# A two-layer decoder on eight cores: the first input transfers divided and put in another order

### What is the reference?

```python
x = _layernorm(x + _L0_attn_ref(x, Wq, bq, Wk, bk, Wv, bv))           # single head, rotary
x = _layernorm(x + _L0_xattn_ref(x, ctx_1024, ctx_1024, mask, ...))    # 16 heads over the context
x = _layernorm(x + _L0_ffn_ref(x, ...))    # single-head attention, then 8 experts of width 512
x = _layernorm(x + _L1_attn_ref(x, ...))
x = _layernorm(x + _L1_xattn_ref(x, ctx_1024, ...))
x = _layernorm(x + _L1_ffn_ref(x, ...))    # top 2 of 8 experts of width 256

# _L0_attn_ref, where every core begins:
q = hidden_states @ Wq.T + bq
k = hidden_states @ Wk.T + bk
v = hidden_states @ Wv.T + bv
q = q * t + rotate_every_two(q) * t        # t: table of sines and cosines
k = k * t + rotate_every_two(k) * t
probs = softmax(einsum('bsh,bth->bst', q, k) / 8)
out = einsum('bst,bth->bsh', probs, v)
```

### What was edited?

The first transfer of `head` takes only tile 0's input and the identity, as two pieces of 512 B in each partition (128 KB rather than 192 KB). The first transfer of `watt` takes only the query and key weights (128 KB rather than 256 KB). Then come the constants as before (93.5 KB), the value weights with their bias row (128 KB, semaphore `value_in`), and tile 1's input (64 KB, semaphore `x1_in`). Context, mask and the rest follow as before, behind five transfers rather than three. TensorE waits for `value_in` between the query and key matmuls and the value matmuls, and for `x1_in` before it transposes tile 1.

```diff
@@ sync engine
-            sp.dma_start(head[:, 0:H_FIRST], t["head"][:, 0:H_FIRST]).then_inc(head_in, 16)
-            at = slice(W_PARTS[0], W_PARTS[1])
-            sp.dma_start(watt[:, at], t["watt"][:, at]).then_inc(watt_in[0], 16)
+            sp.dma_start(head[:, 0:2 * TOKENS].rearrange("p (c k) -> p c k", k=TOKENS)[:, :, 0:P],
+                         t["head"][:, 0:2 * TOKENS].rearrange("p (c k) -> p c k", k=TOKENS)[:, :, 0:P]).then_inc(head_in, 16)
+            sp.dma_start(watt[:, 0:2 * D], t["watt"][:, 0:2 * D]).then_inc(watt_in[0], 16)
             sp.dma_start(head[:, H_FIRST:N_HEAD], t["head"][:, H_FIRST:N_HEAD]).then_inc(head2_in, 16)
+            at = slice(2 * D, W_PARTS[1])
+            sp.dma_start(watt[:, at], t["watt"][:, at]).then_inc(value_in, 16)
+            sp.dma_start(head[:, P:TOKENS], t["head"][:, P:TOKENS]).then_inc(x1_in, 16)
             sp.dma_start(cs[:].rearrange("p t d -> p (t d)"), t["ctx"]).then_inc(ctx_in, 16)
...
@@ TensorE, single(i, a), between the query and key matmuls and the value matmuls
                 if a:
                     pe.wait_ge(*act_w.after("wvo"))
+                else:
+                    pe.wait_ge(value_in, 16)
...
@@ TensorE, tile(i)
                 pe.wait_ge(head_in, 16)
+                if i:
+                    pe.wait_ge(x1_in, 16)
                 transpose(at_bank("x", i), xs[:, i]).then_inc(*pe_did[i].done("x0T"))
```

More of the change, by code:

```diff
@@ L296, in build @@
         head_in, head2_in, ctx_in = sem("head_in"), sem("head2_in"), sem("ctx_in")
+        value_in, x1_in = sem("value_in"), sem("x1_in")
         watt_in = [sem(f"watt_in{n}") for n in range(len(W_PARTS) - 1)]
```

### What did one profiled run look like?

The page is one execution under the profiler, slowest core; times in us unless marked ns, Lnnn a source line. Parts: engine busy times, 40 slices in busy tenths (PEclk is TensorE's granted clock), DMA queues, the critical chain, the costliest instruction groups (busy, mean ns, idle before and its releaser), DMA issues.

```text
span 119.1 us, 3598 instructions; the slowest of 8 cores (116.4 to 119.1 us)
## 1 busy us (share of the span) xinstructions
PE 109.7 (92%) x1334; PEld 90.1 (76%) x1334; DVE 78.6 (66%) x273; ACT 68.6 (58%) x218; POOL 57.0 (48%) x98
## 2 busy tenths in 40 slices
PE   6899989999979999999999999999999999999940
PEld 2477856865669988998889975687677789999930
DVE  0246899555836476568667357637874978898791
ACT  4002327651875837976769556994699972438500
POOL 8400599999414979994998203000115111006512
PEclk9999999999999999999999999999999999999995
DMA  4999999999981000000000000000000000000001
GB/s 86 205 209 295 232 366 283 285 383 312 316 293 62 0 3 6 0 0 6 0 6 0 0 6 0 6 0 6 0 0 6 0 0 0 6 0 0 8 0 44
DMA packets 3489, 10.21 MB, mean 86 GB/s; under 512 B 520, under 2 KB 1168, under 8 KB 3472
## 3 DMA queue, kind: packets, MB, share of 16 engines
q1 hardware_dynamic: 3472, 9.98, 28.1%
HBM read 9.84 MB, written 0.13 MB: 84 GB/s over the span
## 4 chain that ended last, share of the span: by engine, by line
PE 73%; DVE 9%; ACT 8%; DMA 3%; issue 3%; POOLq 1%; POOL 0%; SPq 0%; DVEq 0%
PE bank L415 8%; PE bank L418 7%; PE bank L419 7%; PE bank L420 7%; PE bank L659 6%; PE bank L426 6%; PE bank L558 5%; PE bank L675 5%; PE bank L430 3%; DMA watt<-in_watt 3%; PE bank L541 3%; ACT L729 2%; PE bank L581 2%; ACT pt L774 2%; PE bank L453 2%
## 5 line engine op out<-in xcount | busy, mean ns | idle before, releaser
L1225 POOL TENSOR_TENSOR wmix<-wmix 128x512 f16<-128x512 f32 (+1 forms) x24 | 23.8, 997 | 8.5 <-ACT wmix L885 7.7
L418 PE MATMUL bank<-x,wmix 128*128 128x128 f16 x128 | 23.6, 219 | 0.0
L420 PE MATMUL bank<-x,wmix 128*128 128x128 f16 x128 | 23.6, 219 | 0.0
L419 PE MATMUL bank<-x,wmix 128*128 128x128 f16 x128 | 23.6, 219 | 0.0
L426 PE MATMUL bank<-idle 128*128 128x256 f16 x114 | 18.7, 290 | 0.0
L1243 POOL TENSOR_TENSOR rstd<-ve,half 128x1 f32<-128x1 f32 x8 | 4.6, 576 | 24.3 <-DVE ve L907 24.3
L1239 POOL TENSOR_TENSOR h<-h 128x256 f16<-128x256 f32 x16 | 10.7, 670 | 9.5 <-ACT h L829 7.5
L426 PEld LDWEIGHTS bank<-idle 128*128 128x128 f16 x114 | 11.9, 107 | 2.4 <-issue 0.8
L418 PEld LDWEIGHTS bank<-x,wmix 128*128 128x128 f16 x128 | 12.7, 99 | 0.6 <-ACT h L829 0.4
L419 PEld LDWEIGHTS bank<-x,wmix 128*128 128x128 f16 x128 | 12.5, 98 | 0.3
L420 PEld LDWEIGHTS bank<-x,wmix 128*128 128x128 f16 x128 | 12.5, 98 | 0.0
(11 more groups left out here) (200 smaller groups left out, 256.8 us busy)
## 6 DMA issues: line engine op xcount, KB each, us to landing
wmix<-in_wmix SPq DMA_DIRECT2D x14, 512.0 KB, 16.9
watt<-in_watt SPq DMA_DIRECT2D x1, 900.0 KB, 18.4
watt<-in_watt SPq DMA_DIRECT2D x1, 584.0 KB, 6.9
watt<-in_watt SPq DMA_DIRECT2D x2, 256.0 KB, 4.6
head<-in_head SPq DMA_DIRECT2D x1, 192.0 KB, 2.8
cs<-in_ctx SPq DMA_DIRECT2D x1, 128.0 KB, 4.4
out<-head SPq DMA_DIRECT2D x2, 64.0 KB, 1.5
head<-in_head SPq DMA_DIRECT2D x1, 93.5 KB, 3.9
```

The source lines that it names most:

```text
L418: mm(out, left(0), right(0), start=first, stop=False, skip_group_check=check)
L419: mm(out, left(0), right(1), start=False, stop=False, skip_group_check=check)
L420: return mm(out, left(1), right(0), start=False, stop=last, skip_group_check=check)
L1225: g.tensor_tensor(wmix[:, 1, at], wmix32[:, at], wmix[:, 0, at], ALU.subtract).then_inc(*lo_by_pool.done(n))
```

### How long did it take before?

| | before |
|---|---|
| time, median of 3 runs | 120.91 us (120.26 to 121.39) |
| the profiled execution's own time | 121.01 us |
| its span on the slowest core (core 2) | 119.1 us |
| spans of the other cores | 116.4 to 117.6 us |
| busy on core 2: PE, VectorE, ScalarE, GpSimd | 92%, 66%, 58%, 48% |
| core 2, share of the DMA engines: 3.5 to 4.0, 4.0 to 4.5, 4.5 to 5.0 us | 1.23, 0.10, 0.89 |

### What happened to the run time?

Slower: a run takes 1.3% more time than it did.

Over 16 runs the changed kernel took 122.08 us (120.68 to 126.03), and the kernel before, beside it on the same chip, 121.0 us (119.52 to 121.39). The ratio is 1.0126, with an interval of 1.0085 to 1.0166, so the change made the kernel 1.3% slower. The profiled execution of the changed kernel is itself a long one (123.94 us), so what it shows is larger than it is on average.

The account below looks back on a forecast made before the run. The prediction took the slowest core to set the time, with core 2 held back by late first weights. Its sum was 120.91 - 1.5 (slowest core) - 0.3 (constants) + 0.6 (stall) = 119.7 us, range 118.6 to 121.2.

Parts of the forecast that it names:

- Context and mask come two issues later: Load stream behind the first loads: context and mask are issued two issues later, named beside the 0.6 us stall.
- 192 KB less ahead, so the query and key weights land before 4.7 us on every core: Start: 192 KB of 448 KB leave the front; with weights before 4.7 us, matmuls start at about 5.2 on core 2.
- The slowest core falls to 117.6 us, 1.5 less: Core 2: its 0.6 us at the start and the slow work behind go, leaving the slowest core at some 117.6 us.
- The constants come earlier, worth up to 0.3 us: Start, VectorE's 1.71 us wait for constants on core 3: 192 KB less ahead of them gains up to 0.3 us.
- A stall on one of eight cores, 0.6 us: Start: the new wait for value weights, with context and mask later, costs 0.6 us back on one of eight cores.
- The rival: Start: DMA pause follows a number of pieces, every core gets core 2's gap, about 121.6 us; slower by over 1%: 0.10.

### Why was the prediction wrong?

The prediction was 119.7 us and a gain; the kernel took 122.08 us against 121.0, a ratio of 1.0126 (1.0085 to 1.0166). **The main cause: three first loads became five smaller ones, and the whole stream of loads behind them came later.** From 3 to 6 us the DMA engines moved 107 GB/s in one profile of the changed kernel and 139 in a second, rather than 192 (means of eight cores), and by 15 us 2.83 and 2.92 MB rather than 3.25. At the 266 GB/s that before had from 6 to 15 us, the 0.3 to 0.4 MB are 1.2 to 1.6 us. The loads run without a break until 34 to 36 us, so all later ones come late: the context weights, and the ninth expert load, which comes after ScalarE is ready to cast it. In the second profile the first scores began earlier than before the change, at 6.86 us rather than 7.22, so this was not lost at the start. There five of eight cores waited 1.8 to 3.0 us at the cast and took 118.5 to 121.0 us; the three without the wait took 116.6 to 117.4 us.

What the timed runs show is that transfers alone cost time: with the first three loads untouched and only the context load cut in three, the ratio was 1.0118 (1.0093 to 1.0144), and the slowest core's span rose by 0.7%. Through which wait the time is lost is in part argued. With the ninth expert load issued one place earlier no core waited at the cast in the profile, and the ratio was 1.0041 (0.9984 to 1.0097) against 1.0099 (1.0041 to 1.0156) for the change on the same chip, but these intervals overlap, and the medians of all ten executions (122.18 and 121.73 us) do not show the gain. With the value weights put back into the second transfer the ratio was 1.0151 (1.0096 to 1.0206), while in its profile only one core waited at the cast, 0.58 us. The long waits at the cast, over 2 us, stand only in the two profiles of the change, of executions that took 123.94 and 122.89 us.

**"Context and mask come two issues later" was the step that failed: it got no price of its own, and nothing behind the first loads entered the sum.** The two more transfers alone cost 0.7% to 1.2%, as above, about as much as the whole change. In that kernel the median core kept its 117.0 us, and only the slowest of the eight moved, from 117.9 to 118.7.

**"192 KB less ahead, so the query and key weights land before 4.7 us on every core" failed in one profile and nearly held in the other.** In the first they came after 5.2 us on four of eight cores; before, on none but core 2 later than 4.9. The first transfer gained little from being smaller: 2.3 to 2.8 us from issue to landing at 128 KB, 2.5 to 3.3 us at 192 KB. In the second the last core had them at 4.73 us, and the ratio was still 1.0099. So this step decided little.

**"The slowest core falls to 117.6 us, 1.5 less" failed although the slow stretch went.** The step took it that core 2 was the slowest because its query and key weights came late: a gap of 0.41 us in TensorE's work and slow matmuls behind it. That reading left out a part. The matmuls were slow behind the gap, as three filler matmuls show, on core 2 and then on core 3:

```profile
8.48 0.85 PE L426 MATMUL bank<-idle 128*128 128x256 f16 x3
...
7.68 0.49 PE L426 MATMUL bank<-idle 128*128 128x256 f16 x3
```

In the changed kernel they took 0.49 us on all eight cores in both profiles, also on four cores where TensorE had stood idle for 0.50 to 1.15 us before the query and key matmuls. So the slow stretch does not simply follow from the gap. Core 2 and core 5, the two slowest in the profile of before, also stood idle for 0.68 us at 34 to 36 us, for which the trace names no wait; core 5 had no gap at the start. And over the executions measured later beside the experiments, the kernel before had its slowest core at 117.9 and its median core at 117.0 us, so some 0.9 us was to be had in all, not 1.5.

**"The constants come earlier, worth up to 0.3 us" held as far as it went.** VectorE's use of them began at 5.70 us in one profile and 5.20 in the other, rather than 5.95 (means). It was worth nothing, because TensorE then waited for the value weights: the value matmuls began at 6.90 and 6.46 us rather than 6.06. The 0.3 us was also read on core 3, which was not the slowest, and taken off the slowest core's time.

**"A stall on one of eight cores, 0.6 us" was undersized.** TensorE waited for the value weights on five of eight cores in one profile, 0.21 to 1.46 us, and on seven in the other, 0.27 to 1.24 us. That is still not shown to be the main cause: with the value weights back in the second transfer the loss stayed, though there the query and key weights came after 5.0 us on four cores instead.

**The rival named the right sign, and its number was near by luck.** It said that the pause of the DMA engines at 4.0 to 4.5 us might come after a number of pieces, that every core would then get the gap that core 2 had behind its late weights, and that the time would be 121.6 us. The pause did come earlier: on core 3 the engines ran until 3.8 us before and until 3.2 after, and in both they started again at about 4.6. But only four cores had late weights in one profile and none in the other, and with the first transfer in one piece rather than two per partition the ratio stayed at 1.0125 (1.0076 to 1.0173). The price, as far as it is shown, lay behind the start. It was given a tenth of the chances, too few for a kernel whose load stream is full from 6 to 34 us.

With one joined transfer of 285.5 KB in place of two, the engines moved 216 GB/s from 3 to 6 us, and with the first loads divided 107 and 139. The Trainium skill, in "DMA: Bandwidth & Descriptors", section "Rules for kernel authors", asks for large transfers where bandwidth is wanted, and says that small ones should be joined, with mostly overhead left under 64 KB. These runs agree in direction. At the end of the kernel the faster stream gave 0.999 (0.9941 to 1.0039), no gain.

Three things stay open. Why the DMA engines fall still at all between 3 and 4.6 us was not found. Nor was it found why the lateness falls on some cores: on the core of the second profile that waited longest, the engines still moved 37 GB/s from 37 to 41 us, and on the fastest 3. And the idle stretch of TensorE before the gate matmuls at about 34 us, up to 1.35 us, has no named wait in the trace; it stands on at least one core of every profile here, and on the slowest core in four of the eight, but also on cores that were not slow.

### What carries over to other kernels?

When a queue of loads is full for tens of microseconds, do not take it that its first loads can be divided for nothing: look for the load that is used soonest after it lands anywhere in the stream, and price the delay there. When the metric is the slowest of several cores, a mean gain at the start can count for little: here the first scores began 0.36 us earlier in one profile, and the kernel was 1% slower. Look at more than one profile before the lateness of a load is put down to the change: the same kernel had its first weights after 5.2 us on four cores once, and by 4.73 us on all of them the next time.

### What did the runs show of the hardware?

Two additional transfers, a load of 128 KB cut in three by partitions with the bytes and their order kept, cost 0.7% (the slowest core's span) to 1.2% (the ratio of 1.0118), although a backlog of 7 MB stood behind them.

A stall in the middle can cost twice: behind it, TensorE's clock was at its lower level for some microseconds on some cores. These are windows of two cores of the second profile of the changed kernel (time, then busy time of PE, PEld, VectorE, ScalarE and GpSimd, granted clock, DMA share, GB/s): the fastest, without the wait, and the slowest, which waited 3.03 us at the cast.

```profile
32.00:35.00 3.00, 2.75 (x39) 2.71 (x38) 1.67 (x6) 2.01 (x8) 1.01 (x2) 1.00 0.92 339
37.00:41.00 4.00, 4.00 (x46) 3.51 (x44) 2.04 (x6) 2.52 (x9) 3.92 (x7) 1.00 0.01 3
```

```profile
32.00:35.00 3.00, 1.68 (x42) 1.67 (x39) 0.91 (x3) 0.53 (x3) 0.00 (x0) 1.00 0.98 334
37.00:41.00 4.00, 3.52 (x31) 3.52 (x32) 1.42 (x6) 2.57 (x10) 3.21 (x6) 0.57 0.10 37
```

TensorE of the slow one was busy 1.68 us of 3 before 35 us. What it lost there is the idle stretch without a named wait, not the wait at the cast, in which it had other steps to do:

```profile
34.94 0.17 PE L437 MATMUL bank<-watt,first_row 128*128 128x8 f32 x1 [1.32 <-issue]
```

From 37 to 41 us its granted clock was 0.57 in the mean, which is the lower level of 1.2 GHz for most of it. The other kept 1.00. No core before had such a stretch between its start and its end. The Trainium skill says in "TensorE: Matmul & The Clock Gate", part 1, that the throttled state is the default and that activity releases it; the trace agrees on this core, with 0.57 after the idle time. The same happened behind the wait for the context weights: with the expert load put earlier, TensorE of core 1 waited 1.25 us until 10.68 us, and its clock from 11 to 15 us was 0.63:

```profile
11.00:15.00 4.00, 4.00 (x33) 3.37 (x32) 2.11 (x7) 1.04 (x4) 1.93 (x2) 0.63 0.99 311
```

It does not follow each such stall. In the first profile of the changed kernel core 6 waited 1.41 us for the context weights, and core 5, the slowest at 122.1 us, waited 2.15 us for an expert load; the clock of both stayed at 1.00 from 6 to 60 us. What decides it is not shown here.
